# A pipelined RWKV mixer: another order of the work at the turn of a step

**Profiler page.** One profiled execution on the slowest core, in us unless ns is written; L12 is line 12 of the kernel. 1 busy time (PEld: TensorE's weight loads), 2 busy tenths in 40 slices (PEclk: granted clock), 3 DMA queues, 4 the chain that ended last, 5 costly groups with the idle time before them and its releaser, 6 DMA issues. The chain is left out here.

```text
span 3279.3 us, 88789 instructions
## 1 busy us (share of the span) xinstructions
PE 2515.6 (77%) x36484; PEld 1881.5 (57%) x36484; DVE 2281.7 (70%) x4343; ACT 1064.2 (32%) x2085; POOL 1322.7 (40%) x1009
## 2 busy tenths in 40 slices
PE   5564588888888888888887888861139999999998
PEld 2221255555555555555555555551139888898887
DVE  5444467777777777677777767657946878778785
ACT  4453143434334343434434343430011212212121
POOL 3555233333433333343434333311005565655655
PEclk8877699999899989989889998975569999999999
DMA  5777432323223232323223232213074453544443
GB/s 155 217 215 211 115 92 64 105 58 99 70 80 89 64 105 64 105 58 93 76 72 97 64 105 58 70 47 56 0 80 97 104 116 87 123 100 106 106 94 53
DMA packets 232546, 309.15 MB, mean 94 GB/s; under 512 B 50992, under 2 KB 170752, under 8 KB 230048
## 3 DMA queue, kind: packets, MB, share of 16 engines
q1 hardware_dynamic: 203552, 252.71, 28.6%
q0 software_dynamic: 28672, 51.46, 8.0%
HBM read 186.48 MB, written 107.15 MB: 90 GB/s over the span
## 5 line engine op out<-in xcount | busy, mean ns | idle before, releaser
L1237 POOL TENSOR_TENSOR x<-tt,hpm 128x512 f32<-128x512 f32 x320 | 382.7, 1217 | 597.7 <-DVE tt L1020 575.7
L1885 ACT ACTIVATE logits<-xb,b 128x512 f32<-128x512 f32 x256 | 168.0, 687 | 632.8 <-PE xb L1742 502.5
L1058 DVE TENSOR_TENSOR KG<-KG,full 128x512 f32<-128x512 f32 x192 | 168.8, 879 | 200.7 <-PE lv L755 102.1
L1759 PE MATMUL xb<-w_high,h_high 128*128 128x256 f32 x1024 | 292.2, 285 | 0.0
L1759 PE MATMUL xb<-w_high,h_low 128*128 128x256 f32 x1024 | 289.7, 283 | 0.0
L1759 PE MATMUL xb<-w_low,h_high 128*128 128x256 f32 x1024 | 289.7, 283 | 0.0
L1020 DVE SCALAR_TENSOR_TENSOR tt<-pj,col,bam 128x512 f32<-128x512 f32 x320 | 224.8, 743 | 82.3 <-PE pj L718 74.9
L131 POOL TENSOR_TENSOR w_low<-w,w_high 128x2048 fp32r<-128x2048 f32 x32 | 155.3, 4853 | 270.9 <-DVE w_high L127 259.4
L755 PEld LDWEIGHTS lv<-RF,KG 64*32 64x32 f32 x16384 | 163.3, 114 | 163.4 <-issue 162.9
L755 PE MATMUL lv<-RF,KG 64*32 64x32 f32 x16384 | 181.3, 212 | 90.2 <-DVE accm L1046 50.8
L1920 POOL DMA_INDIRECT out_dram<-out_rows,token x128 | 214.1, 1673 | 62.9 <-issue 37.2
(11 more groups left out here) (242 smaller groups left out, 5886.7 us busy)
## 6 DMA issues: line engine op xcount, KB each, us to landing
hs<-scratch_loT SPq DMA_DIRECT2D x64, 640.0 KB, 8.1
scratch_table<-tbl SPq DMA_DIRECT2D x32, 544.0 KB, 3.3
x<-in_x_dram SPq DMA_DIRECT2D x32, 512.0 KB, 5.1
scratch_hT<-hp SPq DMA_DIRECT2D x32, 512.0 KB, 5.8
hpm<-scratch_hT SPq DMA_DIRECT2D x32, 512.0 KB, 6.2
xm_in<-in_x_dram SPq DMA_DIRECT2D x32, 512.0 KB, 6.8
mb<-scratch_mod SPq DMA_DIRECT2D x32, 512.0 KB, 4.4
scratch_table<-mb SPq DMA_DIRECT2D x32, 512.0 KB, 5.3
```

Source lines behind the costliest of these rows:

```text
L1058: nc.vector.tensor_tensor(K4[:, :, 0, :], K4[:, :, 0, :], f2[:, :, 1:2].to_broadcast([P, n, L]), ALU.mult)
L1237: nc.gpsimd.tensor_tensor(x5[:, slot, c, :], tt[:, (2 * s + c) % T_RING, :], hp[:, row.odd, c, 1:T + 1], ALU.add).then_inc(x5_done.sem, 1)
L1759: last = nc.tensor.matmul(xb.tile(f"Y{j}")[:, (k % 2) * C:(k % 2 + 1) * C], h[:, f, k * P:(k + 1) * P].bitcast(F32R), w[:, f, :].bitcast(F ...
L1885: xb.drain(nc.scalar.activation(h_raw[:, f // 2 % 2, f % 2, :], xb.tile(f"H{g}{f}")[:, 0:TB], ACT.Gelu, bias=b1[:, mid.odd, f:f + 1]), f"H ...
```

**Timings so far.**

| | before |
|---|---|
| median of 3 runs | 3298.79 us (3284.77 to 3306.09) |
| profiled execution | 3281.14 us, span 3279.3 us |
| TensorE busy over the span | 2515.6 us (77%) |
| VectorE busy | 2281.7 us (70%) |
| ScalarE busy | 1064.2 us (32%) |
| GpSimd busy | 1322.7 us (40%) |
| 1200 to 1500 us, inside the mixer | TensorE 248.09 us, VectorE 219.48 us busy, granted clock 0.91 |

**Task.**

```python
def wkv6(r, k, v, w, u):                      # per sequence and head of 64
    y_t[i] = sum_j r_t[j] * (S[i,j] + u[j]*k_t[j]*v_t[i])
    S[i,j] <- S[i,j]*exp(w_t[j]) + k_t[j]*v_t[i]

x5 = x + b_a * miu                            # five mixed inputs: w, k, v, r, g
w = td_miu + tanh(w_in @ tdA) @ tdB
k = k_in @ Wk.T * exp(min(w, 0));  v = v_in @ Wv.T;  r = r_in @ Wr.T
g = tanh(g_in @ Wg1) @ Wg2
x = x + ga * ((groupnorm(wkv6(r, k, v, w, u)) * gamma + beta) * g) @ Wo.T
h = layernorm(x) * (1 + cb) + sb              # then routed experts on h:
xn = h / rms(h) * norm_weight
logits = xn @ router_weight.T + router_bias;  probs = softmax(logits)
# each of 16 experts takes its 1024 best tokens; outputs weighted by probs
```

**Modification.** No operation is added or dropped. Four things stand elsewhere in the instruction streams. At the end of a step VectorE takes the states S first, then the merges of level 1, then its doubling, then `msr`. The table rows `tbl` go from the end of the step into the next one, behind the merge of level 4. TensorE makes their transposes behind tdA, and the logits behind K, ahead of level 16. The softmax follows: its first part stands behind KG on VectorE, and its second part behind the variance.

```diff
 # TensorE, one step
-                if fin:
-                    need(pe, tok_done, fin)
-                    ... transposes XT0, XT1 of tbl
                 if cur:
                     miu(cur, S_W)
                 if old:
                     ... SS (waits for lv.wait_drained(pe, old, "Y1"))
                 if mid:
                     need(pe, upd_done, mid, 1)
                     diagonal(mid, "lv2_")
-                if fin:
-                    ... LG
                 if cur:
                     miu(cur, S_K)
                 if mid:
                     need(pe, upd_done, mid, 2)
                     diagonal(mid, "lv4_")
                 if cur:
                     need(pe, x5_done, cur, 2)
                     project_narrow(cur, "tdA", tdA, S_W, 0)
                     miu(cur, S_V)
+                if fin:
+                    need(pe, tok_done, fin)
+                    ... transposes XT0, XT1 of tbl
                 if mid:
                     need(pe, upd_done, mid, 3)
                     diagonal(mid, "lv8_")
                 if cur:
                     ... tdB, K0, K1
+                if fin:
+                    ... LG
                 if mid:
                     need(pe, upd_done, mid, 4)
                     diagonal(mid, "lv16_")
 # VectorE, one step
                 if cur:
                     blend(cur, S_K)
-                if fin:
-                    ... lgt, lmx, lsh
                 if mid:
                     double(mid, 4)
                     merge(mid, "lv4_", 3)
+                if fin:
+                    need(dve, rr_done, fin)
+                    need_dma(dve, tbl_out, fin, back=2)
+                    for q in range(NC):
+                        last = nc.vector.scalar_tensor_tensor(out=tbl[:, fin.odd, q, 0:C], in0=h2[:, q, :],
+                                                              scalar=rr[:, q:q + 1], in1=nw[:, :],
+                                                              op0=ALU.mult, op1=ALU.mult)
+                    last.then_inc(tok_done.sem, 1)
                 if cur:
                     blend(cur, S_V)
                 if mid:
                     double(mid, 8)
                     merge(mid, "lv8_", 4)
                 ... reciprocal of std, rs, KG
+                if fin:
+                    ... lgt, lmx, lsh
-                if fin:
-                    ... lsum, lrc, tbl[..., C:TW]
                 if mid:
                     double(mid, 16)
 ...
                     ... var
+                if fin:
+                    ... lsum, lrc, tbl[..., C:TW]
                 if cur:
                     blend(cur, S_G)
 ...
                     ... h2
-                if cur:
-                    pj.wait_filled(dve, cur, "lv1_1")
-                    double(cur, 1)
-                    need(dve, acc_zero, cur)
-                    merge(cur, "lv1_", 1)
-                if old:
-                    ... msr
                 if mid:
                     lv.wait_filled(dve, mid, "KV")
                     ... states S
+                if cur:
+                    need(dve, acc_zero, cur)
+                    merge(cur, "lv1_", 1)
+                if cur:
+                    pj.wait_filled(dve, cur, "lv1_1")
+                    double(cur, 1)
                 if old:
-                    ... tbl rows, tok_done
+                    ... msr
```

More of the change, by code:

```diff
@@ L611, in mixer @@
                    [0, 1, 2, 0, 1, 2, 0, 1, 2, 0, 1, 2, 0, 1, 2, 1, 0, 1, 2])
-        tl = Banks(ctx, nc, 6, 2, ["XT0", "XT1", "SS", "LG", "RB0", "RB1", "WO0", "WO1"], "tl")
+        tl = Banks(ctx, nc, 6, 2, ["SS", "XT0", "XT1", "LG", "RB0", "RB1", "WO0", "WO1"], "tl")
         def after(row):
@@ L760, in step @@
             def step(nxt, cur, mid, old, fin):
+                if cur:
+                    miu(cur, S_W)
+                if old:
+                    lv.wait_drained(pe, old, "Y1")
+                    tl.wait_free(pe, old, "SS")
+                    for c in range(CT):
+                        for k in range(2):
+                            last = nc.tensor.matmul(tl.tile("SS")[32 * k:32 * k + 32, 0:TQ], sel[:, c, :],
+                                                    ysq[:, c, k * TQ:(k + 1) * TQ], start=(c == 0), stop=(c == CT - 1))
+                    tl.fill(last, "SS")
+                elif fin:
+                    tl.pass_over(pe, None, after(fin), "SS")
+                if mid:
+                    need(pe, upd_done, mid, 1)
+                    diagonal(mid, "lv2_")
+                if cur:
+                    miu(cur, S_K)
+                if mid:
+                    need(pe, upd_done, mid, 2)
+                    diagonal(mid, "lv4_")
+                if cur:
+                    need(pe, x5_done, cur, 2)
+                    project_narrow(cur, "tdA", tdA, S_W, 0)
+                    miu(cur, S_V)
                 if fin:
@@ L772, in step @@
                         tl.pass_over(pe, None, old, job)
-                if cur:
-                    miu(cur, S_W)
-                if old:
[L777 to L787, removed]
-                if fin:
[L789 to L807, removed]
                 if mid:
@@ L827, in step @@
                         project(cur, f"K{c}", Wk, S_K, c * P, (c + 1) * P)
+                if fin:
+                    tl.wait_drained(pe, after(fin), "XT1")
+                    tl.wait_free(pe, after(fin), "LG")
+                    for q in range(NC):
+                        for c in range(CT):
+                            last = nc.tensor.matmul(tl.tile("LG")[:, q * E:(q + 1) * E], xnT[:, c, q * P:(q + 1) * P],
+                                                    Rw[:, c, :], start=(c == 0), stop=(c == CT - 1))
+                    tl.fill(last, "LG")
+                elif old:
+                    tl.pass_over(pe, None, old, "LG")
                 if mid:
@@ L1118, in step @@
                 if fin:
[L1119 to L1125, removed]
+                    late = after(fin)
+                    tl.wait_filled(dve, late, "LG")
+                    need(dve, kept, fin, back=1)
+                    tl.drain(nc.vector.tensor_tensor(lgt[:, :, :], tl.tile("LG")[:, 0:NC * E].rearrange("p (q e) -> p q e", e=E),
+                                                     rb[:, :].unsqueeze(1).to_broadcast([P, NC, E]), ALU.add), "LG")
+                    tl.wait_drained(dve, late, "LG")
+                    nc.vector.tensor_reduce(lmx[:, :], lgt[:, :, :], AX.X, ALU.max).then_inc(soft.sem, 1)
+                    need(dve, soft, fin, 1)
+                    nc.vector.tensor_tensor(lsh[:, :, :], lgt[:, :, :], lmx[:, :].unsqueeze(2).to_broadcast([P, NC, E]),
+                                            ALU.subtract).then_inc(soft.sem, 1)
+                elif old:
+                    tl.pass_over(None, dve, old, "LG")
                 if mid:
@@ L1167, in step @@
                     nc.vector.tensor_scalar_add(var[:, :], mv[:, :, 1], LN_EPS).then_inc(var_done.sem, 1)
+                if fin:
+                    need(dve, exp_done, fin)
+                    nc.vector.tensor_reduce(lsum[:, :], lex[:, :, :], AX.X, ALU.add).then_inc(soft.sem, 1)
+                    need(dve, soft, fin, 3)
+                    nc.vector.reciprocal(lrc[:, :], lsum[:, :]).then_inc(soft.sem, 1)
+                    need(dve, soft, fin, 4)
+                    nc.vector.tensor_tensor(tbl[:, fin.odd, :, C:TW], lex[:, :, :],
+                                            lrc[:, :].unsqueeze(2).to_broadcast([P, NC, E]), ALU.mult).then_inc(soft.sem, 1)
                 if cur:
@@ L1211, in step @@
                     lv.drain(last, "KV")
-                if old:
[L1213 to L1219, removed]
+                if cur:
+                    need(dve, acc_zero, cur)
+                    merge(cur, "lv1_", 1)
+                if cur:
+                    pj.wait_filled(dve, cur, "lv1_1")
+                    double(cur, 1)
+                if old:
+                    need(dve, ms_done, old)
+                    nc.vector.tensor_scalar(msr[:, :], ms[:, :], 1.0 / C, RMS_EPS, ALU.mult, ALU.add)\
+                      .then_inc(msr_done.sem, 1)
             pipeline(dve, NB, lags, step)
@@ L1262, in step @@
                     add(cur, S_K)
+                if cur:
+                    add(cur, S_V)
+                    add(cur, S_R)
                 if fin:
@@ L1267, in step @@
                                           lgt[:, :, :].rearrange("p q e -> p (q e)")).then_inc(kept.sem, 1)
-                if cur:
-                    add(cur, S_V)
-                    add(cur, S_R)
                 if old:
@@ L1289, in step @@
             def step(nxt, cur, mid, old, fin):
+                if old:
+                    tl.wait_filled(act, old, "SS")
+                    need(act, rs_done, old, back=1)
+                    tl.drain(nc.scalar.activation(std[:, :], tl.tile("SS")[0:HD, 0:TQ], ACT.Sqrt, bias=eps4[:, :]), "SS")
+                elif fin:
```

(11 more changed lines are left out.)

**Estimate beforehand.** The prediction took the mixer as bound by handovers between TensorE and VectorE: 2.7 us gained at the turn, 2.2 lost inside, so 0.5 us per step times 32 steps, 16 us less, 3283 us; it predicted 3280, range 3215 to 3350.

**After the run.** New time over old: 1.0358, so slower.

The changed kernel is slower: 3411.38 us (median of 4 runs, 3405.14 to 3418.81) beside 3297.44 us for the kernel before on the same chip (4 runs). The ratio is 1.0358, with a 95% interval of 1.0331 to 1.0386. The prediction was 3280 us, range 3215 to 3350.

The account below looks back on a forecast made before the run.

Parts of the forecast that it names:

- a chain of handovers between TensorE and VectorE: In the mixer: no engine is full, and the length of this chain in a step is what counts.
- The turn of a step: From the doubling of level 1 to that of level 2, 13.4 us before: 2.7 us less, between 2 and 4.
- a new wait for ba: At the turn: msr behind the doubling starts GpSimd's rr and ba some 2 us later; the first blend waits for ba.
- The four table rows: On VectorE ahead of level 8, behind the additions for k: 2 us for four, against 4.25 us before.
- The way to slower that was named: Rows keep 4.25 us beside GpSimd's additions; level 8 loses 2.3 us more per step, giving 3357 us.
- Level 4 comes 1 to 2 us sooner: Inside the step: level 4 gains 1 to 2 us without logits and softmax in front.
- The loss inside the step: Table rows, transposes and logits ahead of levels 8 and 16, against the gain at level 4: net loss 2.2 us.
- The transposes: On TensorE ahead of level 8, which waits for them: 1 us.
- The logits: Ahead of level 16, where VectorE has nothing to hide them: 1.96 us.

**Why the prediction was wrong.**

The main cause of the slowdown is the new place of the router's part: table rows and transposes ahead of level 8, logits ahead of level 16, and the end of the softmax late. With that move alone, and the turn in its old order, the kernel is 4.4% slower than before; the whole change is 3.6% slower. Two ways in which it costs were shown by taking each away alone:

- Level 8 waits for the table rows on VectorE and for their transposes on TensorE. The way from the doubling of level 4 to that of level 8 grows from 4.61 to 8.44 us, the largest single loss in a step. With the transposes put one place later, behind level 8, this way was 6.34 us and the ratio to the kernel before fell from 1.0358 to 1.0276.
- The end of the softmax releases the table's transfer, and SyncE starts its transfers in program order, so all transfers of a step start together ahead of level 1. TensorE's next block of instructions comes late, and in every second step TensorE stops inside level 1 for up to 6.3 us, where it was up to 2.3 us before. This is 2.02 us per step. With the end of the softmax alone put forward, the stop was back at 2.8 us at most and the ratio fell to 1.0224.

A third was seen and not taken away. TensorE also stops inside levels 2, 4 and 8, in all 20.0 us (14 times) before and 38.8 us (29 times) after between 900 and 2000 us, about 1 us more per step. These stops too end 2.2 to 2.9 us after the start of an instruction packet, though the DMA engines are nearly idle there (a busy share of 0.01 from 1529 to 1545 us). They were 38 to 47 us in every kernel that has the router's part in its new place, and 18.8 us in the one with only the turn changed. Why the packets come late there stays open.

The steps of the prediction, one by one:

- The mixer is bound by a chain of handovers between TensorE and VectorE, not by a full engine. This held: VectorE was busy for 89 us less, and the kernel took 114 us more.
- The turn of a step, from the end of level 1 to the doubling of level 2, becomes 2.7 us shorter, with a new wait for ba. This held: 15.01 to 12.18 us, 2.83 us shorter, with the wait of the products with S gone and VectorE waiting up to 3.8 us for ba. That the figure is right to 0.13 us is in part luck, as it was a choice between 2 and 4. The wait for ba was not the loss: moving msr ahead of the merges took it away and left the ratio at 1.0354, as ba then ran beside the doubling of level 1 and slowed it (its last instruction took 1.75 us in place of 0.68); and with the turn in its old order, where the wait was absent too, the ratio was 1.0443.
- The four table rows take 2 us in their new place. They took 1.66 us. The way to slower that was named, that the rows keep their 4.25 us beside GpSimd's additions, did not happen; the kernel became slower without it.
- Level 4 comes 1 to 2 us sooner without logits and softmax in front of it. This failed. The way from the doubling of 2 to that of 4 became 0.75 us longer: in one of the two steps of the loop it fell from 4.77 to 4.48 us, and in the other it rose from 5.86 to 7.67. Level 4 had waited for VectorE's doubling of level 2 and merge, and not for the logits. That doubling now runs beside GpSimd's additions: its first two instructions took 2.5 us on average, where they took 1.6. With msr ahead of the merges they took 1.5 us and the way was 5.0 us. In the step that became longer, TensorE's stop inside level 4 also grew, from 1.5 to 2.2 us on average.
- The loss inside the step is 2.2 us net. Its own terms do not give this: 2 us for the rows, 1 for the transposes and 1.96 for the logits, less 1 to 2 for level 4, are 3.0 to 4.0 us, and with the 2.7 us of the turn the step would have come out 0.3 to 1.3 us longer, not 0.5 shorter. The sum was also mis-sized: 0.75, 3.83 and 0.84 us up to level 16 make 5.42 us. The transposes were put at 1 us, but TensorE sat idle up to 4.0 us for the table rows ahead of them, and they then took 1.86 us on average. The logits, put at 1.96 us, cost less: the way from the doubling of 8 to that of 16 grew by 0.84. Part of the rest may be the clock, which no run set apart. From 1526 to 1550 us, through levels 2 to 8 of a step, the granted clock was 0.51 of full speed, nearly all of it at the lower level of 1.2 GHz; TensorE had waited 1.99 us for ScalarE before it fell, and waited 2.59 us for VectorE within. The like stretch of the kernel before, 1457 to 1473 us, had 0.72. In the other step of the loop it was 0.74 (1471 to 1487 us) against 0.91 (1514 to 1530 us).
- Nothing was counted for the transfers. This term was missing altogether, 2.02 us per step, since only the engines' own streams were followed and not the queue that the moved softmax releases.

Forecast: 0.5 us less per step; measured: 4.61 us more, the mean over the steps in the middle (the first and last steps, in which not all five sequences are at work, are outside it). The turn was right to 0.13 us, the inside of the step was 3.2 us off, and the transfers added 2.0.

One more thing came out otherwise than expected. Alone, with the table rows left at the end of the step, the new order at the turn makes the kernel 2.1% slower, because the rows then wait for rr and TensorE idles 7.6 us for the rows. So neither half of the change pays alone, and their costs do not add up: with the new order in place, the move of the router's part costs 1.4% and not 4.4%. The gain of 2.8 us at the turn needs both. With the rows gone and the old order kept, the turn is 14.22 us; with the new order and the rows kept, it is 17.5 us; with both changed, 12.18 us. Of the 2.04 us that the new order gives once the rows are gone, 1.5 us are lost again later in the step.

**What to carry to other kernels.**

When work is moved off one handover, look up which handover it lands in front of: here the 4.25 us of table rows left the turn, and 3.8 us came in between levels 4 and 8. Follow each moved signal to every waiter, the transfer queue included, since a queue in program order holds all later transfers behind the one that waits. And a long wait in the list is a cause only once it has been taken away and the time has followed: the 3.8 us for ba went, and the time stayed, as the work that had been waited for slowed another instruction instead.

**What the runs showed of the hardware that was not expected.**

A burst of data transfers can hold up an engine's instructions. From 1446.5 to 1462 us of the changed kernel the DMA engines were busy at nine tenths for most of the time; no instruction packet started between 1437.49 and 1458.57 us, and TensorE stopped for 6.06 us. With the end of the softmax put forward, so that the table's transfer started some 9 us ahead of the next, and TensorE's instructions as they were, the longest gap between two packets in the middle of the mixer was 17.8 us (21.4 in the changed kernel) and the longest stop in level 1 was 2.8 us. The Trainium skill, in "Runtime: NRT & Kernel Launch", section "Instruction fetch mechanics", says that instructions are refilled in blocks of 16 KiB over a DMA queue of their own; the trace agrees, with packets of 16384 bytes. The same section calls the cost of crossing such a boundary mostly hidden; here it was up to 6.3 us in every second step, so the measurement decides.

VectorE's table rows took 470 to 480 ns each where no GpSimd instruction ran beside them. In the kernel before, the first of the four, beside the clearing of acc, took 483 to 485 ns, and the other three, beside ba and WoG, 1253 to 1484 ns: the four took 4.25 us there and 1.66 us here.
